# Attention over just the keys a block sees, values and keys placed by DMA, and other banks, buffers and orders

## What was changed

- A block takes the keys that its queries see (`KEY0`, `WIDTH`: 62, 92, 94, 94, 78, 94, 78, 94, 94, 92, 62) in place of 94 each; the mask matmul comes after the scores, over the columns that differ between the block's queries (`edges`).
- The transposed probabilities go into the block's own score bank, not into a bank of their own. The bank that this frees is the third of the feed-forward's banks.
- The gate has two buffers, `us[n % 2]`; the second lies over weights that are needed only at the start.
- From the second pair on the keys are copied once to `kT` (2 copies a pair) and placed into `kbd` by 8 transfers; the second `kbd` is zeroed at the start by GpSimd.
- The values are written to device memory by one transfer a pair, and read back as windows by 6.
- The tick tables of all engines are new (cut below to one of them).

```diff
+SEEN = [[keys_of(t) for t in range(QB * j, QB * (j + 1))] for j in range(NB)]
+KEY0 = [min(lo for lo, hi in seen) // 2 * 2 if j < NB // 2 else min(lo for lo, hi in seen) for j, seen in enumerate(SEEN)]
+WIDTH = [-(-(max(hi for lo, hi in seen) - k0) // 2) * 2 for seen, k0 in zip(SEEN, KEY0)]
+def edges(j):
+    lo, hi = max(lo for lo, hi in SEEN[j]) - KEY0[j], min(hi for lo, hi in SEEN[j]) - KEY0[j]
+    if lo >= hi:
+        return 0, 1, WIDTH[j]
+    left, right = lo, WIDTH[j] - hi
+    if not left:
+        return hi, 1, right
+    if not right:
+        return 0, 1, left
+    return 0, 2, max(left, right)
...
     'pe.scores': (
...
-        (144, 151, 160, 169, 170, 178, 184, 186, 198, 200, 214),
+        (153, 160, 163, 171, 180, 181, 189, 196, 207, 210, 220),
...
-        S_BANKS, PT_BANK, C_BANK, N_BANK, F_BANK, Z_BANKS = banks[0:2], *banks[2:6], banks[6:8]
+        S_BANKS, C_BANK, N_BANK, F_BANK, Z_BANKS = banks[0:2], *banks[3:6], (banks[6], banks[7], banks[2])
...
         def up_bank(n, m):
-            return Z_BANKS[m % 2] if n < PAIRS - 1 else (*S_BANKS, PT_BANK, C_BANK)[m % 4]
+            return Z_BANKS[m % 3] if n < PAIRS - 1 else (*S_BANKS, C_BANK, Z_BANKS[2])[m % 4]
...
             def load_v(n):
...
-                for t in range(NT):
-                    sp.wait_ge(qk_kept, NT * n + t + 1)
-                    for j in [j for j, tile in V_PARTS if tile == t]:
-                        a, b = max(key_start(j), TT * t), min(key_start(j) + KW, TT * (t + 1))
-                        sp.dma_start(vw[n % 2][a - key_start(j):b - key_start(j), j, 0:HD, :].rearrange("p h v -> p (h v)"),
-                                     qk[a - TT * t:b - TT * t, t, QKC:]).then_inc(v_in[n % 2], 16)
+                sp.wait_ge(qk_kept, NT * (n + 1))
+                rows = v_rows[n % 2]
+                sp.dma_start(rows.rearrange("(t p) c -> p t c", p=TT), qk[:, :, QKC:]).then_inc(v_out, 16)
+                sp.wait_ge(v_out, 16 * (n + 1))
+                for a, b, step, w in V_RUNS:
+                    windows = bass.AP(tensor=rows.tensor, offset=rows.offset + KEY0[a] * QK,
+                                      ap=[[QK, w], [step * QK, b - a], [1, QK]])
+                    sp.dma_start(vw[n % 2][0:w, a:b, 0:HD, :].rearrange("p j h v -> p j (h v)"),
+                                 windows).then_inc(v_in[n % 2], 16)
+            def place_k(n):
+                sp.wait_ge(k_kept, 2 * (n + 1))
+                if n == 1:
+                    sp.wait_ge(kbd_zeroed, 1)
+                else:
+                    sp.wait_ge(scored, NB * (n - 1))
+                for kv in range(HKV):
+                    for at in (HD * kv, QK + HD * kv):
+                        sp.dma_start(kbd[n % 2][at:at + HD, :, kv, :], kT[at:at + HD, :, :]).then_inc(k_in[n % 2], 16)
...
             def keep_k(n, part):
                 act.wait_ge(k_turned, 2 * n + part + 1)
-                if n >= 2:
-                    act.wait_ge(scored, NB * (n - 1))
-                for kv in range(HKV):
-                    o = nc.scalar.activation(kbd[n % 2][:, part, kv, :].bitcast(F32R), k_bank(n, part)[:, 0:T], ACT.Copy,
-                                             scale=kvmask[:, kv:kv + 1])
-                o.then_inc(k_kept, 1)
+                if n:
...
+                    nc.scalar.copy(kT[:, part, :].bitcast(F32R), k_bank(n, part)[:, 0:T]).then_inc(k_kept, 1)
...
             def keep_p(n, j):
...
-                nc.scalar.copy(pT[:, g % 3, :], PT_BANK[0:KW, 0:HKV * QP]).then_inc(p_kept, 1)
+                nc.scalar.copy(pT[0:WIDTH[j], g % 3, :], S_BANKS[g % 2][0:WIDTH[j], 0:HKV * QP]).then_inc(p_kept, 1)
...
             def mid(n, m):
                 act.wait_ge(up_done, MH * n + m + 1)
-                if n:
-                    act.wait_ge(g_scaled, NP * (n - 1) + m // HALFC + 1)
+                if n >= 2:
+                    act.wait_ge(g_scaled, NP * (n - 2) + m // HALFC + 1)
...
             def scores(n, j):
...
                 if g >= 2:
-                    pe.wait_ge(exped, g - 1)
-                k0 = key_start(j)
-                dst = S_BANKS[g % 2][0:QP, 0:HKV * KW]
-                nc.tensor.matmul(dst, identb[0:QP, 0:QP], mask_v[:, j, :].unsqueeze(1).to_broadcast([QP, HKV, KW]),
-                                 start=True, stop=False)
+                    pe.wait_ge(p_kept, g - 1)
+                k0, w = KEY0[j], WIDTH[j]
+                dst = S_BANKS[g % 2][0:QP, 0:HKV * w]
                 for part in range(2):
-                    o = nc.tensor.matmul(dst, q_hl[n % 2][:, j * QB:(j + 1) * QB, :].bitcast(F32R),
-                                         kbd[n % 2][:, part, :, k0:k0 + KW].bitcast(F32R), start=False, stop=(part == 1))
-                o.then_inc(scored, 1)
+                    nc.tensor.matmul(dst, q_hl[n % 2][:, j * QB:(j + 1) * QB, :].bitcast(F32R),
+                                     kbd[n % 2][:, part, :, k0:k0 + w].bitcast(F32R), start=(part == 0), stop=(part == 1))
+                first, cnt, size = edges(j)
...
+                nc.tensor.matmul(over, identb[0:QP, 0:QP], hide,
+                                 start=False, stop=True, skip_group_check=True).then_inc(scored, 1)
...
             def turn_p(n, j):
                 g = NB * n + j
+                w = WIDTH[j]
                 pe.wait_ge(exped, g + 1)
-                if g:
-                    pe.wait_ge(p_kept, g)
                 for kv in range(HKV):
-                    o = nc.tensor.transpose(PT_BANK[0:KW, kv * QP:(kv + 1) * QP], pr[:, g % 3, kv * KW:(kv + 1) * KW],
+                    o = nc.tensor.transpose(S_BANKS[g % 2][0:w, kv * QP:(kv + 1) * QP], pr[:, g % 3, kv * w:(kv + 1) * w],
                                             ident[0:QP, 0:QP])
                 o.then_inc(p_turned, 1)
...
             def up(n, m):
-                banks_free = 2 if n < PAIRS - 1 else 4
+                banks_free = 3 if n < PAIRS - 1 else 4
```

More of the change, by code:

```diff
@@ L69, with keys_of @@
 POSR = NPATCH + 1
-def key_start(j):
-    return min(max(QB * j - HALF_WINDOW, 0), T - KW)
+def keys_of(t):
+    lo = t // SEQ * SEQ
+    return max(t - HALF_WINDOW, lo), min(t + HALF_WINDOW + 1, lo + SEQ)
+SEEN = [[keys_of(t) for t in range(QB * j, QB * (j + 1))] for j in range(NB)]
[11 more added lines that the diff above has]
+    return 0, 2, max(left, right)
+MASK_AT = [0]
+for _j in range(NB):
+    MASK_AT.append(MASK_AT[-1] + edges(_j)[1] * edges(_j)[2])
 def tok_pieces(s):
@@ L100 @@
 C_END = C_HOT + 128 + NPATCH
-V_PARTS = [(j, t) for j in range(NB) for t in range(NT)
-           if key_start(j) < TT * (t + 1) and key_start(j) + KW > TT * t]
+V_RUNS = []
+for _j in range(NB):
+    if V_RUNS:
+        _a, _b, _step, _w = V_RUNS[-1]
+        _gap = KEY0[_j] - KEY0[_j - 1]
+        _wide = max(_w, WIDTH[_j])
+        if _gap in (0, QB) and (_b - _a == 1 or _gap == _step) and KEY0[_j] + _wide <= T:
+            V_RUNS[-1] = (_a, _j + 1, _gap, _wide)
+            continue
+    V_RUNS.append((_j, _j + 1, QB, WIDTH[_j]))
+V_READ = 16 * len(V_RUNS)
 NP = 2
@@ L109 @@
         (4, 5),
[L110 to L116, removed]
+        (19, 21),
+        (69, 73),
+        (137, 142),
+        (219, 223),
+        (294, 300),
+        (374, 381),
+        (451, 454),
     ),
     'pe.project': (
[L119 to L126, removed]
+        (7, 8, 10),
+        (23, 28, 36),
+        (77, 82, 89),
+        (155, 159, 166),
+        (230, 236, 243),
+        (308, 312, 316),
+        (384, 390, 399),
+        (462, 469, 475),
     ),
     'pe.turn_q': (
[L129 to L136, removed]
+        (12, 14, 17),
+        (43, 51, 57),
+        (106, 115, 125),
+        (178, 187, 197),
+        (257, 265, 278),
+        (334, 344, 355),
+        (408, 422, 430),
+        (490, 498, 510),
     ),
@@ L139 @@
         (15, 16),
[L140 to L146, removed]
+        (60, 65),
+        (129, 135),
+        (201, 206),
+        (284, 290),
+        (361, 367),
+        (440, 445),
+        (513, 518),
     ),
     'pe.scores': (
[8 rows of a table removed]
[8 rows of a table added]
     ),
     'pe.shift': (
[8 rows of a table removed]
[8 rows of a table added]
     ),
     'pe.turn_p': (
[8 rows of a table removed]
[8 rows of a table added]
     ),
     'pe.context': (
[8 rows of a table removed]
[8 rows of a table added]
     ),
     'pe.turn_ctx': (
[L189 to L196, removed]
+        (44, 68, 90),
+        (112, 136, 164),
+        (188, 213, 241),
+        (262, 289, 317),
+        (339, 366, 395),
+        (418, 441, 473),
+        (496, 520, 547),
+        (568, 587, 607),
     ),
     'pe.select': (
[L199 to L206, removed]
+        (48, 76, 93),
+        (118, 143, 169),
+        (192, 217, 246),
+        (269, 296, 324),
+        (352, 373, 402),
+        (424, 448, 478),
+        (501, 530, 553),
+        (571, 593, 608),
     ),
     'pe.out_proj': (
[L209 to L216, removed]
+        (55, 79, 96),
+        (124, 156, 172),
```

(356 more changed lines are left out.)

148 lines of the change are left out of this document (87 added, 61 removed), and 174 rows, old and new, of the table ORDER.

## The computation

```python
h = concat([tok(x), txt], axis=1)                       # 16 x 165 x 256
xn = layernorm(h)
q, k, v = rope(xn @ Wq), rope(xn @ Wk), xn @ Wv         # 16 query heads, 4 key heads, 16 wide
scores = einsum('bqhd,bkhd->bhqk', q, repeat(k, 4)) / sqrt(16)
mask = abs(idx[:, None] - idx[None, :]) <= 32
attn = softmax(where(mask, scores, -inf))
h = h + einsum('bhqk,bkhd->bqhd', attn, repeat(v, 4)) @ Wo
z = bit_linear(layernorm(h), w1)                        # 256 -> 1024, row-quantized input
g = silu(depthwise_conv1d(z, conv_w, conv_b))           # three taps along the tokens
h = h + bit_linear(g, w2)                               # 1024 -> 256, row-quantized input
```

## Baseline

| | before |
|---|---|
| median time, 3 runs | 437.11 us (436.68 to 437.63) |
| profiled execution's own time | 435.96 us |
| its span in the profile | 434.2 us |
| TensorE (PE) matmul busy | 357.3 us, 82% |
| VectorE (DVE) busy | 313.8 us, 72% |
| ScalarE (ACT) busy | 277.2 us, 64% |
| GpSimd (POOL) busy | 219.7 us, 51% |
| mean granted TensorE clock | 0.942 |
| chain that ended last, by engine | POOL 37%, PE 27%, DVE 11%, issue 10%, ACT 5%, DMA 5% |

### Its profile

How to read it: one execution, slowest core, us unless ns; L and a number is a source line. 1 busy time by engine, 2 the same in 40 slices (tenths; PEclk the granted TensorE clock), 3 DMA queues, 4 the chain that set the end, 5 groups by cost and what they waited for, 6 DMA issues and landing times.

```text
span 434.2 us, 8318 instructions
## 1 busy us (share of the span) xinstructions
PE 357.3 (82%) x2920; PEld 274.9 (63%) x2920; DVE 313.8 (72%) x644; ACT 277.2 (64%) x523; POOL 219.7 (51%) x244
## 2 busy tenths in 40 slices
PE   1683998997999697998997799899998998936533
PEld 1452776776787486667775687688667766824423
DVE  1147548754599766887897689859976997899972
ACT  2240356776788755876976698679757966661812
POOL 2306379698389623994499309961983016010000
PEclk9998899997899989999999999999999999985956
DMA  8671051000000010001000100010001000000011
GB/s 232 154 169 24 19 203 27 1 18 10 2 1 2 2 39 22 18 17 33 2 13 14 33 0 11 17 33 0 19 10 31 2 2 15 20 2 0 0 32 31
DMA packets 17788, 13.86 MB, mean 32 GB/s; under 512 B 10109, under 2 KB 16698, under 8 KB 17747
## 3 DMA queue, kind: packets, MB, share of 16 engines
q1 hardware_dynamic: 16852, 12.18, 10.9%
q10 hardware_dynamic: 895, 1.16, 1.0%
HBM read 7.91 MB, written 2.70 MB: 24 GB/s over the span
## 4 chain that ended last, share of the span: by engine, by line
POOL 37%; PE 27%; DVE 11%; issue 10%; ACT 5%; DMA 5%; SPq 3%; POOLq 0%; ACTq 0%; DVEq 0%
POOL qkr L1064 7%; POOL rsn L1059 5%; POOL rc L1057 5%; POOL shared L1084 5%; POOL qsp L1076 5%; PE bank L1635 3%; POOL qsp L1072 3%; SPq L996 3%; PE bank L1842 2%; PE bank L1821 2%; DMA cst<-in_consts 2%; POOL shared L1092 2%; POOL qsp L1073 2%; PE bank L1736 2%; POOL rs L1035 2%
## 5 line engine op out<-in xcount | busy, mean ns | idle before, releaser
L1190 ACT COPY pT<-bank 94x480 f32<-94x480 f32 x88 | 49.0, 557 | 20.1 <-PE bank L1754 20.0
L1408 DVE TENSOR_REDUCE mx<-bank 120x4 fp32r<-120x376 f32 x88 | 47.2, 542 | 18.2 <-PE bank L1736 18.2
L1736 PE MATMUL bank<-kbd,q_hl 128*120 128x376 f32 x176 | 57.2, 410 | 0.0
L1754 PE MATMUL bank<-cst,pr 120*94 120x120 f32 x352 | 52.1, 270 | 2.7 <-ACT pT L1190 1.7
L1035 POOL TENSOR_TENSOR rs<-ve,half_neg 110x3 f32<-110x3 f32 x16 | 15.4, 962 | 75.2 <-DVE ve L1436 43.5
L1182 ACT ACTIVATE pr<-bank 120x376 f32<-120x376 f32 x88 | 42.7, 488 | 16.2 <-PE bank L1744 15.4
L1226 ACT ACTIVATE shared<-bank,conv 128x330 f32<-128x330 f32 x64 | 39.4, 633 | 12.3 <-PE bank L1822 11.5
L1821 PE MATMUL bank<-xT_hi,w1T 128*128 128x330 f32 x128 | 45.4, 360 | 2.1 <-DVE shared L1491 1.7
L1484 DVE SCALAR_TENSOR_TENSOR shared<-bank,conv,shared 128x328 f32<-128x328 f32 x64 | 35.3, 555 | 13.9 <-ACT shared L1226 13.2
L1754 PEld LDWEIGHTS bank<-cst,pr 120*94 120x94 f32 x352 | 37.6, 126 | 11.0 <-issue 5.2
L1042 POOL TENSOR_SCALAR xn<-h,mv,rs 110x256 f32<-110x256 f32 x21 | 29.0, 1387 | 25.6 <-PE bank L1674 25.1
(11 more groups left out here) (120 smaller groups left out, 854.8 us busy)
## 6 DMA issues: line engine op xcount, KB each, us to landing
out<-h SPq DMA_DIRECT2D x8, 330.0 KB
wn<-in_w SPq DMA_DIRECT2D x2, 1024.0 KB, 6.7
shared<-in_x SPq DMA_DIRECT2D x4, 432.0 KB
vw<-qk SPq DMA_DIRECT2D x40, 23.5 KB
h<-in_txt SPq DMA_DIRECT2D x1, 770.0 KB
wlT<-in_lin SPq DMA_DIRECT2D x1, 768.0 KB, 7.2
h<-tokp SPq DMA_DIRECT2D x14, 36.0 KB
h<-in_txt SPq DMA_DIRECT2D x1, 448.0 KB
```

What stands on the lines that cost most here:

```text
L1190: nc.scalar.copy(pT[:, g % 3, :], PT_BANK[0:KW, 0:HKV * QP]).then_inc(p_kept, 1)
L1408: nc.vector.tensor_reduce(mx[:, g % 4, :].bitcast(F32R), S_BANKS[g % 2][0:QP, 0:HKV * KW].rearrange("p (k c) -> p k c", k=HKV), axis=AX.X, ...
L1736: o = nc.tensor.matmul(dst, q_hl[n % 2][:, j * QB:(j + 1) * QB, :].bitcast(F32R), kbd[n % 2][:, part, :, k0:k0 + KW].bitcast(F32R), start= ...
L1754: o = nc.tensor.transpose(PT_BANK[0:KW, kv * QP:(kv + 1) * QP], pr[:, g % 3, kv * KW:(kv + 1) * KW], ident[0:QP, 0:QP])
```

## Forecast, written ahead of the run

TensorE was taken to bound the kernel between 110 and 360 us. From 437.1 us, 8 came off for fewer columns and 2 for shorter remaining waits, plus 1 for hops: 428 us, range 417 to 439.

## Measured

New time over old: 0.9507, so faster.

The changed kernel took 415.22 us (median, 414.94 to 416.7) beside 437.01 us before (436.68 to 437.63) on the same chip: a ratio of 0.9507, 95% interval 0.9482 to 0.9531, so 20 to 23 us less. The profiled execution took 415.2 us, with a span of 413.4 us and a mean granted clock of 0.940 (0.942 before): the clock as a whole did not change.

What follows compares the result with a forecast made beforehand.

Steps and rivals of the forecast that it cites:

- ScalarE's relief: Beside TensorE: 42 of 60 masked key copies go, 19 us of ScalarE; with VectorE's fewer maxima, waits shorten 1 to 3 us.
- TensorE as the bound: Between 110 and 360 us TensorE bounds the kernel, busy 45.23 of 50 us in the stretch from 210 us.
- 8 us for 10% fewer score and 40% fewer mask columns: In attention blocks, narrower scores, shifts and masks cut 21 us of rows; about 8 us lie where TensorE bounds.
- some 11: Of the 21 us of score, shift and mask rows removed, some 11 us are real time, because rows overlap.
- The change takes nothing from: Before 110 us, with GpSimd nearly full at rotation, and in the last 34 us of serial feed-forward, the change saves nothing.
- The third feed-forward bank and the second gate buffer: In the feed-forward, they free the up-projections from waiting; no size given.
- The longer hold of the score banks: About 1.2 us more a block, expected to hold; as rival, TensorE waits 1 us a pair beyond savings, 446 us; slower 0.18.
- that the new orders start well ahead: Values and keys go through transfers of a few us, which the new orders start well ahead; no separate size.

## Review

### Why the prediction was wrong

The forecast was 428 us with a range of 417 to 439 and faster as likeliest; the kernel took 415.2. The direction was right, the gain was 21.8 us in place of 9, and the time fell just below the range. The step that failed is the price of ScalarE's relief: it was put, with all other relief, at 1 to 3 us, and the masked key copies alone were worth 13.0.

The main cause of the measured outcome is less work on and in front of TensorE, in orders that are made to use it: ScalarE's masked key copies gone (13.0 us) and narrower blocks of keys (6.9 us). With 94 keys a block put back the changed kernel lost 6.9 us, with the masked key copies of ScalarE put back in place of the keys' transfers 13.0, with both 20.1 of its 21.5 (437 times the ratio's 4.9%), and stood at 435.8 us beside 436.6 of the kernel before. The two cuts do not bring this by themselves: in the old orders and banks the narrower blocks brought 2.0 us, and the kernel with both cuts, even with the values through device memory, took 464.75 us. Nor do the orders: put alone into the kernel before they made it 40 us slower. And the two work together: new orders, banks and value path are worth 1.4 us without the cuts and 6.5 us with the narrow blocks.

Point by point:

- TensorE as the bound, and 8 us for 10% fewer score and 40% fewer mask columns: right in size for the changed kernel, 6.9 us, but in part by luck. The rows of scores, shifts and masks were to fall by 5.5, 3.5 and 12.2 us, 21 in all; the first fell by 6.4, the second not at all (36.2 beside 35.8 us) and the third by 6.7, so 12.7 in all. And of 21 us of rows "some 11" were called real time because of two score matmuls that took 0.65 us together with a mean row of 410 ns; by these numbers it would be 17. One error made up for the other. That the gain would come by the columns alone was wrong: in the old orders the same cut gave 2.0 us, some 3 at the same granted clock.
- ScalarE's relief. The prediction called the 42 masked key copies work "beside TensorE" and gave them and all other relief together 1 to 3 us. This step failed: in the new orders the copies are worth 13.0 us. They hold the bank through which a pair's projections and turns pass for 1.82 us a half in place of 0.43, and with them back TensorE waited 3.4 and 3.1 us for that copy directly and the chain that ended last stood 5.0% on it. TensorE's waits for ScalarE's other results hardly grew (the largest, for the copied probabilities, 3.1 us beside 3.3). That the bank passes the delay on to all that follows it is read from the chain and the waits, not from a run that changed the bank alone. ScalarE's busy share did not tell what waited for these copies.
- "The change takes nothing from" the time up to 110 us, where GpSimd is nearly full, nor from the last 34 us: half wrong. The end fell by 1.0 us only. But from 60 to 110 us GpSimd is busy 37.9 us in place of 43.4 and TensorE 48.4 in place of 46.2, and the start became shorter: the new orders let GpSimd rotate the first tile at 33.26 us in place of 36.97, and the first score matmul started at 47.6 us in place of 53.1. The early start is no gain by itself, though: with the wide blocks and the masked copies both put back, the changed kernel also starts its scores at 47.7 us, and its last score starts at 372.0, later than the 371.1 of before.
- The third feed-forward bank and the second gate buffer were named and not priced. The gate buffer brought nothing visible (415.1 us without it). In the kernel before, up-projections waited only 2.1 us in all, so a bank had little to free there. Without the third bank the changed kernel took 461.8 us, 31.3 us of TensorE's idle time standing in front of up-projections; it is what the new orders rest on, and not a gain that can be added to the others.
- The longer hold of the score banks: rightly judged harmless. TensorE waits for it 3.3 us in all.
- The transfers "that the new orders start well ahead": right, and the change depends on it. Where the keys' transfers are issued at once, the last landed 6.5 to 6.7 us behind the copy in the old orders. The new orders put a pair's first score 6.6 to 10.8 us behind it; the old put it 0.6 to 1.6 us behind the masked copies in six of seven pairs, and with transfers in the old orders six starts of a pair waited 25.5 us. In that kernel the values went through device memory as well. With 17 small value transfers a pair instead, and the stores in their old place, one more start waited, for 15.5 us, as its keys were issued behind a store and 12.8 us of value transfers; the six reads from device memory take SyncE some 5 us.

The Trainium skill, in "DMA: Bandwidth & Descriptors", section "Rules for kernel authors", says to issue a transfer early, compute, and wait on its semaphore late. The traces agree: with the first score due right behind the keys TensorE waited up to 5.1 us a pair, and with 6.6 to 10.8 us between the copy and the score it waited once, for 0.6 us.

What stays open: how the third bank would do under orders written for the old work; how much of the 13.0 us for the copies is ScalarE's time and how much the held bank, and how much of it orders written for the copies would win back; what the way of the values through device memory is worth in the changed kernel, where it was not taken back by itself; and how the 6.9 us divide between fewer keys and fewer mask columns.

### What to carry to other kernels

Price a copy out of PSUM by how long it holds a bank that others queue for, and not only by its engine's busy share. A transfer that replaces a copy pays only if the order leaves it room: count the issue time of every transfer ahead of it in the same queue, and look at how far behind the data its first reader stands. Buffers, work and order can be one change: judge them by taking single parts out of the new kernel as well as by putting them into the old.

### What the runs showed of the hardware

For a row of small transfers the issuing was dearer than the moving. The 8 transfers of the keys (41.2 KB each) took SyncE 0.59 us each to issue, 5.2 us in all, and the landing came 2.1 us (median) after the start of the issue. The 17 value transfers from SBUF to SBUF took 0.72 us each, while one transfer of all values to device memory was issued in 0.30 us (median of eight) and six reads of windows in 4.55 us together. The Trainium skill, in "DMA: Bandwidth & Descriptors", section "Issuing engines are not separate DMA queues", calls the sequencer's time to initiate a transfer "usually small relative to the DMA itself". For these small ones it was not, and the measurement decides: the last of eight was held up by 4.6 us of issuing the seven before it, and by 2.1 us of its own.

The shift matmuls cover 10% fewer columns and their rows did not shrink (417 ns beside 411), and two score matmuls in a row took 0.65 us together beside a mean row of 410 ns. In this case the length of a row was no measure of TensorE's time for a matmul that others closely followed.
